# Stage borders of a graph network kernel: stores by thirds, moved record sends, wider row buffers, shorter routing and sorting steps

## What was changed

- Sort: the tile number of a key comes from four operations (scale, round by adding and taking away a large constant) and no longer from nine comparisons, in two places. Of the 11 one-hot chunks the last two are made by ScalarE, with 30 operations Abs and one Relu each.
- Weights: the backward running maximum is laid out in the order of its reader. The weights are stored in three DMAs, and the first third is loaded again within the same stage.
- Sums: the bias matmul comes ahead of group 8 and no longer ahead of group 0.
- Record sends: edge sums 50, routing 9, experts 80, table 23, second attention 158.
- Routing: the first maximum is found with three operations and no longer with sixteen small ones, and the running counts with one scan for each expert and no longer with one addition for each choice.
- Table: ten row buffers in place of two, so that a copy no longer waits for the store of the row before last.
- Second attention: the two omega matrices are loaded during the experts, with the other weights.

```diff
@@ sort_edges
-                    o.link(nc.vector.tensor_scalar(out, key, float(TR), None, ALU.is_ge))
-                    for k in range(2, NT):
-                        o.link(nc.vector.scalar_tensor_tensor(out=out, in0=key, scalar=float(TR * k), in1=out,
-                                                              op0=ALU.is_ge, op1=ALU.add))
+                    o.link(nc.vector.tensor_scalar(out, key, -0.5 * (TR - 1), 1.0 / TR, ALU.add, ALU.mult))
+                    o.link(nc.vector.tensor_scalar(out, out, WHOLE, None, ALU.add))
+                    o.link(nc.vector.tensor_scalar(out, out, -WHOLE, None, ALU.add))
...
-                for k in range(NCHUNK):
+                for k in range(NCHUNK - BY_ACT):
...
+                for k in range(BY_ACT):
+                    t0 = (NCHUNK - BY_ACT + k) * W
+                    for t in range(t0, t0 + W):
+                        last = nc.scalar.activation(row_hot[:, t], m.iota_row_b[0:TR, 0:TR], ACT.Abs, scale=-1.0,
+                                                    bias=send0.recs[:, t, 1:2])
+                    last.then_inc(away_made, 1)
+                    act.wait_ge(away_made, k + 1)
+                    nc.scalar.activation(row_hot[:, t0:t0 + W], row_hot[:, t0:t0 + W], ACT.Relu, scale=-1.0,
+                                         bias=m.ones[0:TR, 0:1]).then_inc(act_hot_made, 1)
@@ edge_weights
+                ends_at = [-(-k * G0 * GROUP // (rows.PARTS * L)) for k in range(rows.PARTS + 1)]
+                for k, lo, hi in zip(range(rows.PARTS), ends_at, ends_at[1:]):
+                    sp.dma_start(weight_dram.rearrange("(p l) h -> p l h", p=P)[lo:hi], a[lo:hi]).then_inc(stored[k], 16)
+                sp.wait_ge(stored[0], 16)
+                rows.load_weights(sp, weight_dram, 0)
...
-                nc.vector.tensor_tensor(a, a, fac[:].rearrange("p h l -> p l h"), ALU.subtract).then_inc(shifted, 1)
+                nc.vector.tensor_tensor(a, a, high[:], ALU.subtract).then_inc(shifted, 1)
@@ edge_sums
-                pe.wait_ge(bias_in, 16)
-                nc.tensor.matmul(bias_p[:], m.ones[0:1, :], bias_r[:], start=True, stop=True).then_inc(bias_done, 1)
                 for n in range(G0):
                     b = n % 2
+                    if n == 8:
+                        pe.wait_ge(bias_in, 16)
+                        nc.tensor.matmul(bias_p[:], m.ones[0:1, :], bias_r[:], start=True, stop=True).then_inc(bias_done, 1)
@@ sparse_experts
-                for j in range(J):
-                    o.link(nc.vector.tensor_tensor(ahead[:, j + 1], ahead[:, j],
-                                                   rank_p[0:TR, (J + j) * n_exp:(J + j + 1) * n_exp], ALU.add))
+                for e in range(n_exp):
+                    o.mark(nc.vector.tensor_tensor_scan(ahead[:, 1:J + 1, e], m.ones[0:TR, 0:J], totals[:, :, e], 0.0,
+                                                        ALU.mult, ALU.add))
@@ first_of
-    for e in range(1, out.shape[2]):
-        o.link(nc.vector.tensor_tensor(out[:, :, e], hit[:, :, e], taken, ALU.is_gt))
-        o.link(nc.vector.tensor_tensor(taken, taken, hit[:, :, e], ALU.max))
+    o.link(nc.vector.tensor_tensor(out, hit, mid(down, 1, NT), ALU.mult))
+    o.link(nc.vector.tensor_reduce(top, out, AX.X, ALU.max))
+    o.link(nc.vector.tensor_tensor(out, out, mid(top, 2, n), ALU.is_equal))
@@ collect_and_tabulate
-        rows_sb = s.sb("rows", [TR, 2, D])
+        rows_sb = s.sb("rows", [TR, NT, D])
...
-                    if t >= 2:
-                        act.wait_ge(stored[t % 2], 16 * (t // 2))
@@ MixWeights.load, called by ScalarE during the experts
+        eng.wait_ge(self.cleared, 1)
+        for k, w in enumerate(self.omegas):
+            for h in range(2):
+                eng.dma_start(self.om[h * HD:(h + 1) * HD, k, h * HD:(h + 1) * HD], w).then_inc(self.loaded, 16)
@@ gps_kernel: shares of the record sends
-share1(0, 36)   share1(36, 50), share1(50, 138)   share1(138, 162)   share1(162, ER)
+share1(0, 50)   share1(50, 59), share1(59, 139)   share1(139, 162)   share1(162, ER)
```

More of the change, by code:

```diff
@@ L30 @@
 PAD_ROW = 999.0
+WHOLE = 1.5 * 2.0 ** 23
 def n_groups(edges):
@@ L189, in sort_edges @@
     NCHUNK = n_batches // CH
+    BY_ACT = 2
     with Stage(nc, "sort") as s:
@@ L233, in sort_edges @@
         ranked, hi_made, pick_steps, placed = (s.sem(n) for n in ("ranked", "hi_made", "pick_steps", "placed"))
+        rows_made, away_made, act_hot_made = (s.sem(n) for n in ("rows_made", "away_made", "act_hot_made"))
         totals_made, tiles_summed, order1 = (s.sem(n) for n in ("totals_made", "tiles_summed", "order1"))
@@ L310, in _ @@
                                                       op0=ALU.mult, op1=ALU.add))
+                nc.vector.tensor_copy(recs[:, :, 1], row_b[:]).then_inc(rows_made, 1)
                 o.link(nc.vector.tensor_tensor(tile_hot[:], mid(tile_of[:], 2, NT),
@@ L321, in _ @@
                 o.link(nc.vector.tensor_copy(recs[:].bitcast(I32)[:, :, 0], other_i[:]))
+                dve.wait_ge(rows_made, 1)
                 dve.wait_ge(hist_done, 1)
@@ L401, in _ @@
             def _(act):
+                W = CH * BATCH
+                act.wait_ge(rows_made, 1)
+                for k in range(BY_ACT):
[7 more added lines that the diff above has]
+                                         bias=m.ones[0:TR, 0:1]).then_inc(act_hot_made, 1)
                 for n in range(n_batches):
@@ L410, in _ @@
                 for t in range(T):
-                    if t % (CH * BATCH) == 0:
-                        pe.wait_ge(hot_made, t // (CH * BATCH) + 1)
+                    k = t // (CH * BATCH)
+                    if t % (CH * BATCH) == 0 and k < NCHUNK - BY_ACT:
+                        pe.wait_ge(hot_made, k + 1)
+                    elif t % (CH * BATCH) == 0:
+                        pe.wait_ge(act_hot_made, k - (NCHUNK - BY_ACT) + 1)
                     last = nc.tensor.matmul(hist_p, row_hot[:, t], tile_hot[:, t], start=(t == 0), stop=(t == T - 1))
@@ L611, with __init__, clear @@
 class MixWeights:
-    def __init__(self, s, wq, wk, wv, wo):
+    def __init__(self, s, wq, wk, wv, wo, omegas):
         self.W = [s.sb(n, [P, KC, D]) for n in ("Wq", "Wk", "Wv", "Wo")]
         self.rows = [wq, wk, wv, wo]
-        self.loaded = s.pool_dma_sem("mix_weights")
-        self.n_loads = 16 * 4 * KC
+        self.om, self.omegas = s.sb("om", [P, 2, P]), omegas
+        self.loaded, self.cleared = s.pool_dma_sem("mix_weights"), s.pool_dma_sem("om_cleared")
+        self.n_loads = 16 * (4 * KC + 4)
+    def clear(self, nc):
+        nc.vector.memset(self.om[:], 0.0).then_inc(self.cleared, 1)
     def load(self, eng):
+        eng.wait_ge(self.cleared, 1)
+        for k, w in enumerate(self.omegas):
+            for h in range(2):
+                eng.dma_start(self.om[h * HD:(h + 1) * HD, k, h * HD:(h + 1) * HD], w).then_inc(self.loaded, 16)
         for W, rows in zip(self.W, self.rows):
@@ L669, with attention @@
     LAID = 10 + NT
-def attention(nc, m, name, wq, wk, wv, wo, side, bias=None, omegas=None, held=None, filters=None):
+def attention(nc, m, name, wq, wk, wv, wo, side, bias=None, held=None, filters=None):
     with Stage(nc, name) as s:
@@ L678, in attention @@
         KV = s.sb("KV", [P, KC, P + 2])
-        om = s.sb("om", [P, 2, P])
+        om = held.om if held is not None else None
         pair = s.sb("pair", [P, 2])
@@ L709, in attention @@
             loads.append((bo[:], bias))
[L710 to L713, removed]
         n_loads = 16 * len(loads)
         n_q = NCH * 2
-        L1 = omegas is not None
+        L1 = held is not None
         with s.block() as block:
@@ L724, in _ @@
             def _(sp):
-                if L1:
-                    sp.wait_ge(ready, 1)
                 for dst, src in loads:
@@ L730, in _ @@
                     filters.load(sp)
-                sp.wait_ge(loaded, n_loads)
+                if loads:
+                    sp.wait_ge(loaded, n_loads)
                 if filters is not None:
@@ L736, in _ @@
             def _(pe):
-                pe.wait_ge(loaded, n_loads)
+                if loads:
+                    pe.wait_ge(loaded, n_loads)
                 if held is not None:
                     pe.wait_ge(held.loaded, held.n_loads)
-                pe.wait_ge(ready, 4)
+                pe.wait_ge(ready, 3)
                 def queries(n):
@@ L926, in _ @@
                 o = Order(dve, order)
-                nc.vector.memset(om[:], 0.0).then_inc(ready, 1)
                 o.mark(nc.vector.memset(KV[:], 0.0))
@@ L1402 @@
     NB = 5
+    PARTS = 3
     def __init__(self, nc, s, XL_dram, rec_dram):
@@ L1409, in __init__, with load_weights @@
         self.gathered = [s.pool_dma_sem(f"rows{b}") for b in range(self.NB)]
+        self.wts = s.sb("wts", [P, G0, Q * H])
+        self.wts_in = [s.nc.alloc_semaphore(f"wts_in{k}") for k in range(self.PARTS)]
+    def load_weights(self, sp, weight_dram, k):
```

(66 more changed lines are left out.)

6 lines of the change are left out of this document (2 added, 4 removed).

## The program it belongs to

```python
edge_index = jnp.stack([src, dst])          # 40000 edges, 1250 nodes, x is 1250 x 512 f32
xn = _layernorm(x)
x = x + _L0_gnn_ref(xn, edge_index, ...) + _L0_mix_ref(xn, ...)        # GATv2 with 8 heads, linear attention
x = x + _L0_ffn_ref(_layernorm(x), ...)                                # top-1 of 8 experts
xn = _layernorm(x)
x = x + _L1_gnn_ref(xn, src, dst, edge_attr_20, edge_weight, edge_attr_3, ...) + _L1_mix_ref(xn, ...)
x = x + _L1_ffn_ref(_layernorm(x), ...)                                # top-2 of 8 experts

def _L0_gnn_ref(...):                       # what the stages "weights" and "sums" compute
    alpha = jnp.einsum('ehc,hc->eh', leaky_relu(x_l[src] + x_r[dst]), att)
    ea = jnp.exp(alpha - segment_max(alpha, dst)[dst])
    w = ea / jnp.maximum(segment_sum(ea, dst)[dst], 1e-16)
    out = segment_sum(w[:, :, None] * x_l[src], dst)
    return elu(out + bias) + x
def _L0_ffn_ref(...):                       # the routing
    probs = softmax(xt @ Wr + br); G, idx = max(probs), argmax(probs)
    y = G[:, None] * (expert idx applied to xt)
```

## Where the time went without the edit

| what | value |
|---|---|
| median of three runs | 3990.64 us |
| profiled execution's own time | 3994.82 us |
| span of its trace | 3993.0 us |
| TensorE matmul busy | 3380.4 us (85%) |
| VectorE busy | 2308.6 us (58%) |
| GpSimd busy | 2040.3 us (51%) |
| ScalarE busy | 1346.9 us (34%) |
| mean granted TensorE clock | 0.922 |

### Its profile

The page is one execution under the profiler, slowest core; times in us unless marked ns, Lnnn a source line. Parts: engine busy times, 40 slices in busy tenths (PEclk is TensorE's granted clock), DMA queues, the critical chain, the costliest instruction groups (busy, mean ns, idle before and its releaser), DMA issues. The chain is left out here.

```text
span 3993.0 us, 40889 instructions
## 1 busy us (share of the span) xinstructions
PE 3380.4 (85%) x12635; PEld 1911.5 (48%) x12636; DVE 2308.6 (58%) x3331; ACT 1346.9 (34%) x2945; POOL 2040.3 (51%) x1879
## 2 busy tenths in 40 slices
PE   6888977999919999557598799999999972999994
PEld 6885433444405544334475344444444452445552
DVE  8862246999976777710323688888888842011111
ACT  0121103555510000211231577777777741000000
POOL 2777776777636777767677444444444402000002
PEclk9999988999959999769698899999999995999997
DMA  2002027888867777356211433333333306232422
GB/s 86 3 3 45 3 44 204 233 230 230 210 115 222 221 215 213 83 163 212 67 10 10 131 91 91 92 95 95 93 91 91 93 15 217 102 118 80 155 77 85
DMA packets 242715, 462.36 MB, mean 116 GB/s; under 512 B 104792, under 2 KB 115120, under 8 KB 242311
## 3 DMA queue, kind: packets, MB, share of 16 engines
q0 software_dynamic: 120000, 305.04, 29.5%
q1 hardware_dynamic: 120263, 151.20, 11.9%
q10 hardware_dynamic: 2304, 4.20, 0.3%
HBM read 410.92 MB, written 48.61 MB: 115 GB/s over the span
## 5 line engine op out<-in xcount | busy, mean ns | idle before, releaser
L2721 PE MATMUL edges_sum_p<-edges_msg,edges_hot 128*125 128x512 f32 x1408 | 618.9, 592 | 1.6 <-DVE all_XT L2589 1.6
L2529 POOL DMA_INDIRECT edges_rows_g<-T,edges_idx x352 | 436.4, 1240 | 151.9 <-issue 82.3
L170 POOL DMA_INDIRECT rec<-sent_recs,sent_place x330 | 403.1, 1221 | 193.5 <-issue 101.0
L170 POOL DMA_INDIRECT rec<-sent_recs,all_place x320 | 388.2, 1213 | 147.5 <-issue 107.6
L1417 POOL DMA_INDIRECT gat_xl<-XL,gat_recs x360 | 353.4, 982 | 181.9 <-issue 107.2
L1774 PE MATMUL sums_sum_p<-gat_xl,sums_hot 128*125 128x512 f32 x720 | 401.7, 651 | 40.5 <-issue 38.9
L2066 PE MATMUL moe_up_p<-moe_xt,moe_W 128*128 128x512 f32 (+10 forms) x1280 | 397.8, 473 | 6.8 <-DMA moe_W<-in_L_ffn_W 4.5
L2721 PEld LDWEIGHTS edges_sum_p<-edges_msg,edges_hot 128*125 128x125 f32 x1408 | 257.9, 188 | 300.3 <-issue 300.3
L2708 PE MATMUL edges_w_p<-filters_wf,edges_ht 128*128 128x512 f32 x704 | 321.6, 600 | 6.1 <-ACT edges_w_p L2657 6.1
L2066 PEld LDWEIGHTS moe_up_p<-moe_xt,moe_W 128*128 128x128 f32 x1280 | 241.0, 193 | 166.3 <-issue 91.5
L2645 ACT ACTIVATE edges_msg<-edges_msg,edges_recs 128x128 f32<-128x128 f32 x1056 | 317.8, 387 | 3.4 <-DVE edges_msg L2578 3.4
(11 more groups left out here) (476 smaller groups left out, 5917.5 us busy)
## 6 DMA issues: line engine op xcount, KB each, us to landing
moe_W<-in_L_ffn_W SPq DMA_DIRECT2D x16, 1024.0 KB, 8.3
moe_W<-in_L_ffn_w_gate SPq DMA_DIRECT2D x8, 2048.0 KB, 7.7
moe_W<-in_L_ffn_w_up SPq DMA_DIRECT2D x8, 2048.0 KB, 13.6
moe_W<-in_L_ffn_w_down SPq DMA_DIRECT2D x8, 2048.0 KB, 18.5
scores_rows_r<-scores_rows SPq DMA_DIRECT2D x15, 750.0 KB
moe_rows<-moe_zeros SPq DMA_DIRECT2D x1, 6400.0 KB
gat_xl<-XL,gat_recs POOLq DMA_INDIRECT x360, 3.8
edges_rows_g<-T,edges_idx POOLq DMA_INDIRECT x352, 3.6
```

Of the source, the lines that this page charges most:

```text
L170: self.nc.gpsimd.indirect_dma_start(out=self.dram[:, :], out_offset=IndirectOffsetOnAxis(ap=self.place[:, j:j + 1], axis=0), in_=self.recs ...
L2529: nc.gpsimd.indirect_dma_start(out=rows_g[:, b, q, :], out_offset=None, in_=table[:, :], in_offset=IndirectOffsetOnAxis(ap=idx[:, b, q:q + ...
L2721: last = nc.tensor.matmul(sum_p[0:TR, part * 512:(part + 1) * 512], hot[:, b, q], msg[:, b, q, F1 + part * 512:F1 + (part + 1) * 512], sta ...
```

## Measured

Change in run time: -0.13%.

The changed kernel takes 3986.64 us, the median of 20 runs from 3977.49 to 3990.68, beside 3990.51 us for 20 runs of the kernel before. The ratio is 0.9987, with a 95% interval from 0.9982 to 0.9993. The gain is real but a tenth of the 41 us that were forecast, and the time lies above the range of 3937 to 3964 us. The ratios in this document, with their 95% intervals, are those of the record's own comparison of single runs; they differ by up to 0.001 from the quotients of the medians printed beside them.

What follows compares the result with a forecast made beforehand. It took the chains that end stages while other engines idle as the bound and added up their losses: 7 + 6.5 + 7.4 + 8.5 + 4 + 8 = 41 us, giving 3949 us, between 3937 and 3964.

Steps and rivals of the forecast that it cites:

- the store by thirds: Weights stage: splitting the store gives nothing, as a 4.4 us memset hides the load; 1.5 us lost to three competing DMAs.
- Sort and softmax weights: Start to the weights' store: 9.5 us less, from a shorter VectorE sort (7 us) and a contiguous subtract (2.5 us).
- The moved bias matmul: Sums: TensorE's first sum waits for the bias though its messages were ready earlier; moving the matmul gives 5.4 us.
- The 14 sends moved into this stage: Sums: the 14 added record sends fit in the stage's tail with 2 us to spare.
- First routing, five sends fewer: First mixture: GpSimd's sends end after the places are ready; five fewer at 1.49 us each give 7.4 us.
- Eight sends fewer beside the experts: First mixture's experts: sends end later than the rest; eight fewer give 12 us, cut to 8.5 by the last store.
- Taking 3.5 us off: First mixture's experts: the last store was to limit the gain from fewer sends, 8.5 us in place of 12.
- The table stage: Stage after the first mixture: its changes were to give 4 us.
- The second attention: Stage after the table: no gain, since its 158 sends bound it.
- Second routing: Second mixture: two searches at 2.5 us and 20 additions at 0.19 us go, for eight scans: 8 us.
- Bound by VectorE: Second routing: VectorE's chain was taken as the limit, so its shortening was to count as 8 us.
- a lower clock in the convolution: Convolution, 1060 us: TensorE's clock five hundredths lower returns 50 us, giving 3999 us; ending slower for any reason had chance 0.02.

## Review

### Why the prediction was wrong: two stores on one DMA engine

**The main cause.** The forecast said of the store by thirds that it gives nothing, and took 1.5 us for three DMAs that compete with a load. That step failed. Cutting 128 partitions into 43, 43 and 42 put two of the three stores on a single DMA engine: for some 30 us in which no engine computes, the trace shows the 16 DMA engines at a mean busy share of 0.06, a sixteenth, and 25 to 28 GB/s, but for the time of one load in between. The two stores hold 968 KB (0.99 million bytes), which at 26.5 GB/s is 37 us. The stretch from the stores to the next stage grew from 14.4 to 46.4 us. With this cut alone in the kernel before, the stretch was 46.4 us again and the kernel took 4023.0 us, beside 3988.6 us. With everything else of the change kept and the cut moved to 48 and 96, the stretch was 16.7 us and the kernel took 3957.1 us, inside the predicted range, so that three DMAs with a load beside them cost 2.3 us, near the forecast 1.5; at 46 and 92, two times a prime, the share was 0.13, the stretch 29.6 us and the time 3966.9 us; with one undivided store 16.1 us and 3952.4 us. Splitting as such, and the load among the stores, are thereby excluded as the cause of the 30 us.

The Trainium skill has this rule (DMA: Bandwidth & Descriptors, section "Why a DMA increments its semaphore by 16 and not by 1"): a DMA uses the largest number of engines, up to 16, that divides the size of the slowest dimension on both of its sides (a dimension of size 1 is passed over), and 127 partitions run on one. By that rule 43 partitions get one engine, 46 two, 48 sixteen; the shares of 0.06, 0.13 and about 1 agree. The same page's Specifications give about 27 GiB/s (29 GB/s) for one engine; the 25 to 28 GB/s seen here are a little under it.

**The other terms of the sum, 43 us before the store's 1.5 us are taken off, came to 40 us, but by misses that made up for each other.** That they nearly agree in sum is luck.

- Sort and softmax weights, forecast 9.5 us: 10.4 us. Four operations in place of nine took 3.1 us off ahead of the histogram, as forecast, and the histogram ended 4.7 us earlier. So the two one-hot chunks given to ScalarE were worth 1.6 us, forecast about 1, because TensorE needs 3.36 us for each. Another 3.1 us went between the histogram and the subtract, as forecast, and the subtract fell by 2.55 us.
- The moved bias matmul, forecast 5.4 us: TensorE's first sum did come 5.4 us earlier after the memset that opens the stage of the sums (7.45 us in place of 12.80), but only 1.8 us were left at the end of the stage. GpSimd's gathers, which run without a pause at 5.0 us per group of 512 edges where TensorE's steady pace is 4.3 us, set the pace. They wait for the first group's sums, and started 4.3 us earlier after the memset (14.9 us in place of 19.3). Of these 4.3 us, 0.7 went in the gathers and 1.8 behind the last of them, in TensorE's sums of the last group. In the kernel after, the granted clock in that group was 0.72, and two of its matmuls took up to 2.05 us; in the kernel before it was 1.00, and two took 1.10 us. The moved matmul alone does not bring this about: of the other changed kernels, all with the matmul moved, those with the weights stored at cuts of 48 and 96 or in one piece were granted 0.74 there, but the one with cuts at 46 and 92 was granted 1.00. The 14 sends moved into this stage did fit: GpSimd's idle time at its end fell from 24.2 to 3.7 us.
- First routing, five sends fewer, forecast 7.4 us: 7.5 us. The places, the row numbers to which GpSimd scatters, were ready 4.0 us earlier after the logits (11.9 us in place of 15.9), forecast 3.5. GpSimd's sends still end last there, at 1746.51, with the fill with zeros right beside. The gain needs both: with the old routing put back, and the weights stored by 48, 48 and 32 partitions, the places came last and the first scatter 2.5 us later.
- Eight sends fewer beside the experts, forecast 12 us, cut to 8.5 by the last store: 12.4 us. Taking 3.5 us off was not borne out. The last send still ended later than the last store was issued, and the table stage's first gather follows the end of the last send by 7.3 us, as before (7.5), so the sends still seem to end this stage. The last store is close behind: with stores of 48, 48 and 32 partitions in the weights stage that gather came 8.8 us after the last send. The timeline after shows the last stores, the last send and that gather:

```profile
1886.85 5.96 SPq L2080 DMA_DIRECT2D moe_y<-moe_y_sb  x2
...
1893.77 1.19 POOL L171 DMA_INDIRECT rec<-sent_recs,all_place  x1 [0.30 <-issue]
...
1902.29 1.22 POOL L2201 DMA_INDIRECT all_XN<-moe_y,moe_all_fetch  x1 [7.33 <-POOLq L113]
```

- The table stage, 4 us: 4.1 us. The second attention, nothing: 1.4 us.
- Second routing, forecast 8 us: 1.7 us. This step failed too. "Bound by VectorE" was true of the kernel before, by about 2 us only: the next limit, a fill of 6400 KB with zeros, was issued 22.0 us ahead of the first scatter and lasts 18.8 to 20.2 us. The sum had no term for it. VectorE's chain did become 8.0 us shorter; with the old routing put back the first scatter came 2.0 us later only, and with the fill done twice 18.8 us later.

**The way to end slower** that was named, a lower clock in the convolution, did not come about: from the second attention's first send to the second router's logits the stretch took 1.4 us less (granted clock from 2017 to 3310 us: 0.96, and 0.97 before). The danger lay in a step written off as neutral.

### What to carry to other kernels

Before a DMA is split along partitions, look at the number of partitions of each part: 43 ran on one DMA engine, 46 on two, 48 on all sixteen, and an uneven cut at multiples of 16 cost 0.6 us beside an undivided store. A DMA share near 0.06 (one sixteenth) while all engines stand idle is how this looks in a profile. When a chain that ends last is shortened, find what ends next and by how much: here a fill in the background ended only about 2 us earlier and kept 6 of 8 us.

### What the runs showed of the hardware that was not expected

- The stores of 484 KB of SBUF by 43 partitions moved 25 to 28 GB/s in all at a DMA share of 0.06 once nothing else ran; those of 46 partitions moved 54 GB/s at 0.13; the three stores by 48, 48 and 32 partitions ran at a share of about one, at up to 340 GB/s with the gathers beside them.
- A fill of 6400 KB of DRAM from a broadcast SBUF tile took 18.8 us, so about 350 GB/s, with the DMA engines at a share of about one in its middle.
- An Abs of ScalarE on 125 x 125 bf16 with a bias for each partition took 0.29 us in a row of 30 (8.79 us), and the Relu on 125 x 3750 took 3.42 us, so ScalarE made two one-hot chunks in 24.4 us while VectorE needed 3.98 us for each of its own.
